# Ordering the first transfers of a four-block transformer kernel

**Profile.** The page is one execution under the profiler, slowest core; times in us unless marked ns, Lnnn a source line. Parts: engine busy times, 40 slices in busy tenths (PEclk is TensorE's granted clock), DMA queues, the critical chain, the costliest instruction groups (busy, mean ns, idle before and its releaser), DMA issues. The chain is left out here.

```text
span 443.9 us, 7614 instructions; the slowest of 8 cores (433.7 to 443.9 us)
## 1 busy us (share of the span) xinstructions
PE 383.8 (86%) x2870; PEld 305.4 (69%) x2870; DVE 267.9 (60%) x611; ACT 217.3 (49%) x464; POOL 156.3 (35%) x240
## 2 busy tenths in 40 slices
PE   8779888983889999998977898999898976888867
PEld 6757677973766666587976775665597964555566
DVE  3525565541868666437476777664447454999552
ACT  4553344410056566844723165557834423977443
POOL 2407999000027501905020068005632012757010
PEclk9899999996989999999999789999999997999999
DMA  7999100799633200000095522200000559000000
GB/s 202 294 336 195 67 1 0 173 166 113 119 117 125 74 5 2 3 8 5 13 133 88 94 106 97 74 3 7 2 9 1 86 78 286 3 1 0 1 0 25
DMA packets 14784, 34.56 MB, mean 78 GB/s; under 512 B 1674, under 2 KB 10635, under 8 KB 13132
## 3 DMA queue, kind: packets, MB, share of 16 engines
q1 hardware_dynamic: 14748, 34.08, 34.1%
HBM read 24.90 MB, written 0.95 MB: 58 GB/s over the span
## 5 line engine op out<-in xcount | busy, mean ns | idle before, releaser
L1096 ACT ACTIVATE probsT<-ps 128x512 f32<-128x512 f32 x128 | 69.9, 594 | 38.7 <-PE ps L764 37.9
L436 POOL TENSOR_TENSOR rstd<-veps,neg_half 128x2 f32<-128x2 f32 x15 | 10.5, 701 | 147.5 <-DVE veps L1318 140.7
L764 PE MATMUL ps<-q_ring,k_ring 128*128 128x256 f32 x256 | 53.0, 299 | 4.0 <-DMA q_ring<-shift 3.4
L1437 DVE TENSOR_REDUCE neg_max<-ps 128x1 f32<-128x512 f32 x64 | 42.6, 687 | 19.2 <-PE ps L725 19.1
L764 PEld LDWEIGHTS ps<-q_ring,k_ring 128*128 128x128 f32 x256 | 44.3, 196 | 11.9 <-ACT probsT L1096 4.5
L1430 DVE TENSOR_REDUCE neg_part<-ps 128x2 f32<-128x512 f32 x64 | 40.8, 683 | 15.7 <-PE ps L717 15.2
L1157 ACT ACTIVATE hid_hi<-ps,vec 128x256 fp32r<-128x256 f32 x56 | 26.5, 474 | 43.0 <-PE ps L942 43.0
L466 POOL TENSOR_TENSOR w_lo<-w,w_hi 128x256 fp32r<-128x256 f32 x64 | 47.2, 769 | 0.0
L942 PE MATMUL ps<-h_hi,w_hi 128*128 128x256 f32 x112 | 34.1, 305 | 8.6 <-DVE hid_lo L1555 7.0
L777 PE MATMUL ps<-probsT,v_aug 128*32 128x256 f32 x512 | 40.6, 392 | 0.7 <-ACT shift L1089 0.7
L717 PE MATMUL ps<-k_ring,q_ring 128*128 128x256 f32 x128 | 31.6, 350 | 11.0 <-issue 7.2
(11 more groups left out here) (160 smaller groups left out, 912.5 us busy)
## 6 DMA issues: line engine op xcount, KB each, us to landing
w<-in_w SPq DMA_DIRECT2D x8, 1024.0 KB, 6.8
k_ring<-stage SPq DMA_DIRECT2D x18, 256.0 KB, 6.5
q_ring<-stage SPq DMA_DIRECT2D x15, 256.0 KB, 9.3
ada_rest<-in_ada_w SPq DMA_DIRECT2D x1, 3584.0 KB, 23.9
w_qkv<-in_wqkv SPq DMA_DIRECT2D x4, 768.0 KB, 6.8
k_ring<-sel_rows SPq DMA_DIRECT2D x1, 2560.0 KB
w_o<-in_wo SPq DMA_DIRECT2D x3, 512.0 KB, 3.4
ada_first<-in_ada_w SPq DMA_DIRECT2D x2, 512.0 KB, 9.9
```

The source lines that it names most:

```text
L764: last = mm(ps[:, TS[u % 2], NC * j:NC * (j + 1)], k_ring[:, i, P * kt:P * (kt + 1)], q_ring[:, c, i, :], start=True, stop=True)
L1096: A(probsT[:, u % PT, :], ps[:, TS[u % 2], :], ACT.Exp).then_inc(S["exp_done"], 1)
L1437: V.tensor_reduce(neg_max[:, gg, qt, j:j + 1], ps[:, bank, :], AX.X, ALU.max, negate=True).then_inc(S["max_done"], 1)
```

**Old kernel.**

| | us |
|---|---|
| time before, median of 3 (range) | 442.41 (441.09 to 444.63) |
| time of the profiled execution | 445.81 |
| span of the slowest core in it (core 6) | 443.9 |
| spans of the eight cores | 433.7 to 443.9 |
| TensorE matmul busy | 383.8 (86%) |
| VectorE busy | 267.9 (60%) |
| ScalarE busy | 217.3 (49%) |
| GpSimd busy | 156.3 (35%) |

**Reference program.**

```python
# block 0: one head of 256
h = film(rmsnorm(x, norm1_w), cond, film1_w, film1_b)   # norm * (1 + scale) + shift
Q, K, V = h @ q_w + q_b, h @ k_w + k_b, h @ v_w + v_b
attn = softmax(einsum('bnd,bmd->bnm', Q, K) * D ** -0.5)
x = x + (einsum('bnm,bmd->bnd', attn, V) @ proj_w + proj_b)
h = film(rmsnorm(x, norm2_w), cond, film2_w, film2_b)
x = x + gelu(h @ mlp_w1 + mlp_b1) @ mlp_w2 + mlp_b2
# blocks 1 and 2: 16 heads; shifts, scales and gates from silu(cond) @ w + b
# block 3: 16 heads, scores minus a distance, a mask; scale and shift from gelu(cond) @ Wt + bt
```

**Modification.** There are three edits. SyncE waits for `x` and the first conditioning weights before it issues the rest of the conditioning weights; for the projection weights before it issues `w_1`; and for all conditioning weights before it issues the constant rows and what follows them. The modulated values of the first norm are written to PSUM, one bank for each half of the channels, and no longer to the SBUF tile `hf`. Of the parameters that `rest_params` formed in the attention of block 0, the two for block 0's own second norm stay there; the others are formed in the MLP of block 0, behind the fourth hidden tile of the first chunk.

```diff
+        def first_hf(c, t):
+
+            return ps[:, norm_bank(0, 0, c) if t else PK[c], NC * t:NC * (t + 1)]
...
             sp.dma_start(w_qkv[:], wqkv[0]).then_inc(S["ld_wqkv"], 16)
             sp.dma_start(rows[:, VB0:VB0 + 1, :], rows_in[:, VB0:VB0 + 1, :].broadcast_to([P, 1, D])).then_inc(S["ld_vb"], 16)
+            sp.wait_ge(S["ld_ada0"], 16)
+            sp.wait_ge(S["ld_x"], 16)
             sp.dma_start(ada_first[:, :, N:P * ADA_TILES[0]], ada_w[:, :, N:P * ADA_TILES[0]]).then_inc(S["ld_ada"], 16)
             sp.dma_start(ada_rest[:], ada_w[:, :, P * ADA_TILES[0]:]).then_inc(S["ld_ada"], 16)
+            sp.wait_ge(S["ld_wqkv"], 16)
             sp.dma_start(w_1[:], w1[0]).then_inc(S["ld_w1"], 16)
+            sp.wait_ge(S["ld_ada"], 32)
             sp.dma_start(rows[:, 0:VB0, :], rows_in[:, 0:VB0, :].broadcast_to([P, VB0, D])).then_inc(S["ld_rows"], 16)
             sp.dma_start(w_2[:], w2[0]).then_inc(S["ld_w2"], 16)
...
-                    A(h_hi[:, c, t, :], hf[:, t, :], ACT.Identity).then_inc(S["h_rounded"], 1)
+                    A(h_hi[:, c, t, :], hf[:, t, :] if (l, which) != (0, 0) else first_hf(c, t), ACT.Identity).then_inc(S["h_rounded"], 1)
...
+            def second_params():
+                STT(out=par[:, 0, A2, :], in0=mod(0, 2), scalar=1.0, in1=v("n2w0"), op0=ALU.add, op1=ALU.mult)
+                V.tensor_copy(par[:, 0, B2, :], mod(0, 3)).then_inc(S["params_set"], 1)
+                dve.wait_ge(S["params_set"], 2)
+
             def rest_params():
-                STT(out=par[:, 0, A2, :], in0=mod(0, 2), scalar=1.0, in1=v("n2w0"), op0=ALU.add, op1=ALU.mult)
-                V.tensor_copy(par[:, 0, B2, :], mod(0, 3))
...
-                    TSC(hf[:, t, :], ps[:, norm_bank(l, which, c), NC * t:NC * (t + 1)], par[:, l, a, t:t + 1], par[:, l, b, t:t + 1],
+                    to = hf[:, t, :] if (l, which) != (0, 0) else first_hf(c, t)
+                    TSC(to, ps[:, norm_bank(l, which, c), NC * t:NC * (t + 1)], par[:, l, a, t:t + 1], par[:, l, b, t:t + 1],
                         ALU.mult, ALU.add).then_inc(S["hf_ready"], 1)
                 for t in range(DT):
                     dve.wait_ge(S["h_rounded"], 2 * (n - 1) + t + 1)
-                    last = TT(h_lo[:, c, t, :], hf[:, t, :], h_hi[:, c, t, :], ALU.subtract)
+                    last = TT(h_lo[:, c, t, :], hf[:, t, :] if (l, which) != (0, 0) else first_hf(c, t), h_hi[:, c, t, :], ALU.subtract)
...
                 bias_ada(ADA_REST, W, NT, 2)
-                rest_params()
+                second_params()
...
+                        if f == 3:
+                            rest_params()
                         if f >= 3 and f - 3 < GATES:
                             set_gate(PK[2] if f % 2 else OB, f - 3)
```

**Effect.** The kernel now needs 1.2% more time.

The changed kernel takes 448.09 us (median of 4, 447.95 to 448.21); the kernel before takes 443.52 us (441.09 to 448.73) with the runs made beside it. The ratio is 1.0121, 95% interval [1.007, 1.0172]: slower, clear of the noise. The profiled execution took 448.2 us; its slowest core is core 7 with 446.4 us, and the cores lie between 437.6 and 446.4.

What follows compares the result with a forecast made beforehand. The prediction took GpSimd's chain behind the row constants to bound the opening's gain. From 442.4 us it took 1.8 for earlier constants and added 0.3 for moved parameters: 440.9 us, range 437.3 to 444.0.

Steps and rivals of the forecast that it cites:

- the moved parameters cost little ... they delay one split by under 2 us, partly hidden: +0.3: MLP of block 0: the moved parameters delay one split by under 2 us, +0.3 us; removing them from the attention gains nothing.
- The sum: Whole kernel: 442.4 us, less 1.8, plus 0.3 for the moved parameters, gives 440.9 us.
- the projection 2 us and the conditioning 4 to 5 us earlier: Opening, TensorE: gating later transfers brings both weight loads forward, starting the first projection and remaining conditioning earlier by these amounts.
- the gain survives only as far as the row constants land earlier: GpSimd's chain to the norm factors: it waits for row constants until 44.94 us; they land 1.5 to 2 us earlier.
- the 1.8 us put down for the transfers: Opening: the -1.8 us term in the sum, with the row constants put 1.5 to 2 us earlier than 44.94.
- The share of the PSUM banks: First norm in the opening: the two PSUM banks count as part of the earlier projection, with no term added.
- The strongest way to the other side: Opening: the pause and crowded transfers land the row constants 2 us later, GpSimd's chain shifts whole, time 444.4 us.

**Why the prediction was wrong.**

The forecast was 440.9 us, with 437.3 to 444.0 as range; measured were 448.09 us, 1.0121 [1.007, 1.0172] of the kernel before. The main cause is a collision that it did not look for. Among the 19 small VectorE operations moved into the MLP of block 0 are copies from SBUF to SBUF, and they now meet GpSimd's clearing of the query ring, a memset of 6.92 us. The first copy that meets it takes 6.73 us, until the clearing ends; TensorE waits 7.87 us for VectorE's sum of the first gate, which stands behind these copies, and then works at half clock. The MLP stretch, from the second norm of block 0 to the first norm of block 1 in the second chunk, grows from 33.7 to 44.4 us on the mean of the cores. Undoing this edit alone brought the stretch back to 33.7 us and the ratio to 0.9967 [0.9913, 1.0021]; making it alone in the kernel before gave 44.4 us and 1.0074 [1.0048, 1.01]; and writing the same copies with a second source in SBUF, in the same place, gave 36.5 us and 0.9903 [0.9866, 0.9941].

**The step that failed: "the moved parameters cost little ... they delay one split by under 2 us, partly hidden: +0.3".** The term measured +10.7 us on the MLP stretch, and made alone the move cost 3.3 us of the whole time (0.0074 x 444.07). It was priced by the duration of the instructions at their old place, from a window of 25 VectorE instructions in 2.69 us. The core it was read from had GpSimd idle there until 44.94 us, and the same copy took 0.17:

```profile
42.62 0.17 DVE L1278 COPY par<-vec 128x2 f32<-128x2 f32 x1
```

At the new place it has to wait for GpSimd's instruction. The warning stood in the trace of before: the clearing, 6.93 us from 66.57, in the middle of that MLP. VectorE's own work then had an operand in PSUM or two sources in SBUF and ran at its usual durations (0.42 us for a split), so nothing in VectorE's rows showed it.

The Trainium skill, "SBUF — State Buffer", section "Who interferes with whom", says that copies and tensor_scalar can take the pair of ports that VectorE shares with GpSimd, and that whoever starts first has it for the whole instruction. The trace agrees: 6.73 us beside a clearing of 6.92 that had started 0.21 us earlier. By the same section of the Trainium skill an operation with two SBUF inputs contends with a GpSimd instruction that reads SBUF and not with one that only writes it. The trace agrees here too: 1.25 us beside the add of rows, 0.14 beside the clearing.

**A second step missed: the gain returned in the next attention.** The sum stopped at the first norm of block 1. In the kernel before, TensorE reached the first matmuls of block 1's attention that need the key ring 21.8 us after the ring's rows were issued, and waited 2.3 to 7.2 us. With the longer MLP it reached them at 25.0 to 25.9 us, the wait was 0 to 1.5, and the attention stretch (to block 1's second norm) fell from 76.4 to 70.4 us. On the mean 4.6 of these 6.0 us are the wait; no run changed the ring's transfers by themselves, so the cause is read from the rows. The two stretches give +10.7 - 6.0 = +4.7, and the mean span of the cores grew by 4.6. With the collision taken out by the second source, the MLP is only 2.8 us longer and the attention still 5.9 us shorter. That is 3.1 of the 5.6 us by which the mean span of that kernel is below the kernel before (432.9 against 438.5). Another 2.1 lie ahead of the second norm (47.3 against 49.4), where two profiles with the old order of transfers differ by 1.1 (49.4 and 48.3), so this part is not shown to come from the edits.

**The opening: "the projection 2 us and the conditioning 4 to 5 us earlier".** Too large. As means of eight cores the projection began at 15.56 instead of 15.94 us and the conditioning at 27.27 instead of 27.93. On the slowest core the large conditioning load was issued at 9.66 where core 6 before had issued it at 5.61, and took 19.3 instead of 23.9 us to land: the later issue ate most of the faster landing. The conditioning itself became longer, 5.3 instead of 4.6 us on the mean to the first scores. It took 3.6 us on core 4, where the clock stayed at 1.00, and 6.4 on core 7, where TensorE had idled 4.10 us ahead of it and the clock was 0.51 at 30 to 35 us; over 4.9 us it took on seven cores, and on four before. The first scores stood at 32.5 us before and 32.6 after.

**The bound on GpSimd's chain: "the gain survives only as far as the row constants land earlier", by 1.5 to 2 us.** This was read from the slowest core, where GpSimd waited 3.77 us for them; on cores 0, 2, 4 and 7 it did not wait at all. On the mean the add began at 40.2 before and 40.0 after, and the second norm's factor at 49.4 in both. On core 7 after the change the factor waited 5.44 us for VectorE. So the 1.8 us put down for the transfers did not show in these rows. In the whole time it can be told neither from zero nor from the forecast: with the parameters put back, the ratio of 0.9967 [0.9913, 1.0021] is -3.9 to +0.9 us. The share of the PSUM banks in the time was not measured by itself. In the trace, the first two subtractions that form the low part of the norm (`h_lo`), beside GpSimd's splitting of the weights, took 1.29 to 1.36 us before and 0.76 to 0.88 after.

**The strongest way to the other side** was the row constants landing 2 us later, 444.4 us. It was the wrong way: the rows were not later on the mean, and the time lies above it.

**What to carry to other kernels.**

Before an operation is moved to another place in its engine's order, look at what the other engines run there: its price is its duration beside those instructions, and a small SBUF-to-SBUF copy on VectorE can cost as much as the GpSimd work that it meets (6.73 us of a clearing of 6.92, and 7.01 us of one cut in eight). A wait of this kind shows as a long busy instruction that ends with an instruction of the other engine, so check instructions whose duration is far above their size. And a sum needs the next place where two chains meet: here 6.0 of the 10.7 us came back in the next stage, where TensorE no longer had to wait for a transfer.

**What the runs showed of the hardware.**

The wait does not need a large VectorE operation: two elements per partition waited 6.73 us. Operations on VectorE with two SBUF sources passed at 0.14 us beside the same clearing, while the `TENSOR_TENSOR` of the changed kernel took 6.48 only because it stood behind blocked copies; with these in two-source form it too takes 0.14.

Cutting the clearing into eight instructions, with VectorE as in the changed kernel, did not bound the wait to one of them: the copy took 0.76 us on one core, 1.65 on three and 7.01 on four. What decides which engine goes next between instructions issued back to back stays open.

What looks like the same contention ate part of the earlier weights in the opening. GpSimd's splitting of the weights began earlier (12.65 us on core 7 of the changed kernel, 13.93 on core 6 before) and met the parameters of the first norm on VectorE, which had taken 0.16 us each on core 6 before. On six of the eight cores one of them took 0.69 us or more, and on one before; core 7:

```profile
12.65 4.16 POOL L528 TENSOR_TENSOR wqkv_lo<-w_qkv,wqkv_hi 128x256 fp32r<-128x256 f32 x6 [2.01 <-ACT wqkv_hi L1188]
12.79 0.61 DVE L1264 SCALAR_TENSOR_TENSOR par<-ada,vec 128x2 f32<-128x2 f32 x1
...
13.40 0.69 DVE L1267 TENSOR_SCALAR qk_par<-vec 128x2 f32<-128x2 f32 x1
```
